# Expert stage two of a transformer: biases added by VectorE in place of bias products on TensorE, and row numbers copied for four slots at once

## The chip, the cores and the metric

The kernel runs on one core of one Trainium2 chip. The metric is the device time of one execution in microseconds (us); lower is better. A core has five engines that run side by side and meet through semaphores: TensorE (PE in the rows; its weight loads are PEld), VectorE (DVE), ScalarE (ACT), GpSimd (POOL) and SyncE (SP, which here only issues DMAs).

## The reference, cut to what matters

There are 32 batches of 128 tokens with 128 features. Two layers of cross-attention and mixture of experts follow one another. The second mixture is the part that changes. Its experts are gated and have biases:

```python
def _expert(x, w1, b1, w3, b3, w2, b2):                # H = 176, E = 8, top 2 of 8
    h = jax.nn.silu((x @ w1 + b1) * (x @ w3 + b3))
    return h @ w2 + b2
...
rw = zeros((T, E)).at[arange(T)[:, None], idx].add(w)  # weights of the two experts chosen
oe = einsum('teh,ehd->ted', silu((x@w1 + b1) * (x@w3 + b3)), w2) + b2
y = einsum('te,ted->td', rw, oe)
z = _expert(xf, sw1, sb1, sw3, sb3, sw2, sb2)          # one expert that every token goes through
return y + z
```

The first mixture (8 experts, 512 hidden features) has no biases.

## The kernel before

**Stages.** Attention of layer 0, experts of layer 0, attention of layer 1, experts of layer 1. Each attention scatters its normalised tokens, with GpSimd's indirect DMAs, into regions of a DRAM tensor `rows`, one region for each expert. Each expert stage then works through tiles of 128 rows: 72 routed tiles in either layer (a tile's expert is read from a map, `emap`, and its place in `rows` from `rowmap`), and in layer 1 also 32 tiles for the expert that all tokens go through, here called shared tiles. In layer 1 the 104 tiles run in the order 26 shared, 72 routed, 6 shared (`SHARED_FIRST` = `FIRST` = 26). The first 22 shared tiles are fitted between the last steps of the attention (`SLOTS_AT`), so that their work stands in each engine's stream where that table puts it.

**One tile of layer 1**, n, by the names in the code:

- `load` (SP) reads 128 rows into buffer n % 8 of `xs`; a routed row carries in its last column the number of the row of `results` to which its output goes.
- `take` (TensorE) transposes the tile, ScalarE copies it to `xsT`.
- `widen` (TensorE) multiplies it with the 352 columns of both up-projections, as fp32, and adds the biases by a second, bf16 product (L1311): a matrix of ones (`three`) times `w["B1"]`, whose first three rows hold the bias split in three bf16 parts and whose other rows are zero.
- `hidden` (VectorE) copies 176 columns out of PSUM (L1267) and multiplies them with the other 176, read from PSUM (L1268).
- ScalarE takes the SiLU (L1216); TensorE turns the result (`turn_hidden`, L1324), ScalarE copies it, TensorE multiplies with the second weights (`narrow`, L1333); VectorE copies the output (`y_copy`, L1275) into buffer n % 8 of `ys`.
- GpSimd scatters a routed tile's output into `results` (`send`, L1181) by the row numbers in `xi`, which `note` (L1174) copies from `xs` beforehand, one tile at a time, so that the buffer of `xs` can be loaded again.

**Order.** Every engine's stream is fixed when the program is built. On TensorE a step n is: `widen(n)`, `take(n+2)`, `turn_hidden(n-1)`, `narrow(n-2)`. On VectorE: `hidden(n)`, `y_copy(n-2)`. An engine waits in its own stream, and all that stands behind waits too. SP's DMAs of all kinds go into one hardware queue.

**The start of the routed tiles.** SP fills the regions' ends (L296), waits until all scatters and fills have landed (`rows_in_place`), and then issues the loads of the routed tiles. After the last routed tile SP waits until all results are stored, and a closing stage (`combine`) reads the two results of each token, weighs and adds them.

Of the kernel before, what the change touches and what calls it, by code (L numbers as in the profile page):

```python
# [14 lines left out]
U32 = mybir.dt.uint32  # L15
# [19 lines left out]
NBP = 128  # L35
NB = -(-(NBE + 2 * D) // NBP) * NBP
SLOTS = 2 * N // 128 + E
# [125 lines left out]
def attention(nc, st, layer, w):  # L163
# [25 lines left out]
    bv = sb("bv", [128, 128])  # L189
    bo = st["parts"][:, NBE + layer * D:NBE + (layer + 1) * D]  # L190

# [839 lines left out]
def experts(nc, st, layer, w, maps_set, x_updated):  # L1031
# [50 lines left out]
    def wait(eng, s, value):  # L1082

        if value > 0:
            eng.wait_ge(s, value)
# [17 lines left out]
    def sent_before(n):  # L1103

        return len([m for m in range(FIRST, min(n, FIRST + SLOTS)) if m % U == n % U])

    def noted_before(n):

        return min(max(n - FIRST, 0), SLOTS)

# [14 lines left out]
    def load(sp, n):  # L1125

        s, i = n % U, routed(n)
        wait(sp, xsT_ready, n - (U - 1))
        if routed(n - U) is not None:
            wait(sp, xi_copied, noted_before(n - U + 1))  # L1130
        if i is not None:
            r = nc.s_assert_within(sp.value_load(rowmap[0:1, i:i + 1]), 0, SHARED - 128,
                                   skip_runtime_bounds_check_because="the map's rows are those of its experts' tiles")
            sp.dma_start(xs[:, s, :], rows[bass.ds(r, 128), :]).then_inc(xs_in[s], 16)
        else:
            r = SHARED + batch_of(n) * 128
            sp.dma_start(xs[:, s, 0:D], rows[r:r + 128, 0:D]).then_inc(xs_in[s], 16)
# [29 lines left out]
    def gpsimd(pool):  # L1167

        def note(n):

            s = n % U
            wait(pool, ys_out[s], 16 * sent_before(n))
            pool.wait_ge(xs_in[s], 16 * (n // U) + 16)
            nc.gpsimd.tensor_tensor(xi[:, s:s + 1], xs[:, s, D:D + 1].bitcast(U32), st["zero"][:, 0:1], ALU.add).then_inc(xi_copied, 1)  # L1174

        def send(n):

            s = n % U
            pool.wait_ge(ys_ready, n + 1)
            pool.wait_ge(xi_copied, noted_before(n + 1))  # L1180
            nc.gpsimd.indirect_dma_start(results[:, :], bass.IndirectOffsetOnAxis(xi[:, s:s + 1], 0), ys[:, s, :], None)\  # L1181
                .then_inc(ys_out[s], 16)

        def take_results(c, half):
            pool.wait_ge(weighted, 2 * c + (half + 1))
            y = [yg[:, k, c * U + half * HU:c * U + (half + 1) * HU, :] for k in range(2)]
            nc.gpsimd.tensor_tensor(y[0], y[0], y[1], ALU.add).then_inc(summed, 1)
            pool.wait_ge(summed, 2 * c + (half + 1))

            pool.wait_ge(ys_ready, slot_of((c + 1) * U - 1) + 1)  # L1190
            xb = x[:, c * U + half * HU:c * U + (half + 1) * HU, :]
            nc.gpsimd.tensor_tensor(xb, xb, y[0], ALU.add).then_inc(x_done, 1)

        note(FIRST)
        for n in range(FIRST, FIRST + SLOTS):
            if n + 1 < FIRST + SLOTS:
                note(n + 1)
            send(n)
        if two:
            for c in range(CH):  # L1200
                take_results(c, 0)
                take_results(c, 1)
# [52 lines left out]
    def vector(dve):  # L1255
# [7 lines left out]

        def hidden(n):
            dve.wait_ge(up_ready, n + 1)

            steps.then(dve, V.tensor_copy(hb[:, n % 2, :], up[n % 2][:, 0:F]))  # L1267
            V.tensor_tensor(hm[:, n % 2, :], hb[:, n % 2, :], up[n % 2][:, F:UW], ALU.mult).then_inc(hb_ready, 1)  # L1268

# [11 lines left out]

        late = 2 if two else 1
        if not two:
            dve.wait_ge(st["weights_in"], st["n_weights"])
            w1_copy(0)
        for n in range(NS + late):
            if two and live(n):
                hidden(n)
            if not two and live(n + 1):
                w1_copy(n + 1)  # L1290
            if live(n - late):
                y_copy(n - late)
            yield n

    def tensor(pe):
        pe.wait_ge(st["weights_in"], st["n_weights"])
        pe.wait_ge(st["bias_in"], 16)

# [6 lines left out]
        def widen(n, e):  # L1305

            pe.wait_ge(xsT_copied, n + 1)
            if two:
                wait(pe, hb_ready, n - 1)
                nc.tensor.matmul(up[n % 2][:, 0:UW], xsT[:, n % 3, :], of_expert(W1, e), start=True, stop=False)  # L1310
                nc.tensor.matmul(up[n % 2][:, 0:UW], three[:, :], of_expert(w["B1"], e), start=False, stop=True).then_inc(up_ready, 1)  # L1311
                return
            pe.wait_ge(w1_copied, n + 1)
            for c in range(FC):
                last = nc.tensor.matmul(hTp[n % 2][:, c, :], w1s[:, n % 2, c * 128:(c + 1) * 128], xsT[:, n % 3, :],  # L1315
                                        start=True, stop=True)
            last.then_inc(hT_ready, 1)
# [42 lines left out]
def build(nc, dram):  # L1360

    with ExitStack() as ctx:
# [3 lines left out]
        def pb(name, shape):  # L1366
# [11 lines left out]
        st["filling"] = dram["filling"]  # L1378
        st["ctxT_dram"], st["n_consts"], st["n_weights"] = dram["ctxT"], 16 * 5 + 4, 16 * 4

# [9 lines left out]
        w1 = {"W1": sb("W1_1", [128, E + 1, 2 * F1]), "W2": sb("W2_1", [128, E + 1, 2, D]),  # L1390
              "B1": parts[:, 0:NBE].rearrange("k (e f) -> k e f", e=E + 1)}

# [17 lines left out]
              "yg": first_w[:, :].rearrange("p (k b d) -> p k b d", k=2, d=D)}  # L1410
        hw = sb("hw", [128, 4 * F1 + 512])
        sh["hb"], sh["hm"] = (hw[:, at:at + 2 * F1].rearrange("p (s f) -> p s f", s=2) for at in (0, 2 * F1))
        sh["h"] = hw[:, 4 * F1:4 * F1 + 512].rearrange("p (s f) -> p s f", s=2)
        sh["w1s"] = sb("w1s", [128, 2, F0])
# [6 lines left out]
                    (first_w[:, half:2 * half], dram["e0_W2"].rearrange("p e c d -> p (e c d)"))]  # L1421
        prefetch += [(w1[k][:], dram[f"e1_{k}"]) for k in ("W1", "W2")]
        for name in ("consts_in", "ident_ready", "weights_in", "maps_ready", "x_out", "bias_split", "bias_out", "bias_in", "h_set"):
            st[name] = ctx.enter_context(nc.semaphore(f"{name}_all"))
# [32 lines left out]
        def _(sp):  # L1457
# [20 lines left out]
            for n in range(8, SHARED_FIRST):  # L1478
                e1["load"](sp, n)
            a1["rows_in_place"](sp)  # L1480
            for g in range(len(GROUPS) - LANES, len(GROUPS)):
                a1["rows_stored"](sp, g)
# [46 lines left out]
def layout(v):  # L1529
# [31 lines left out]
    out["e1_W2"] = w2.reshape(E1 + 1, 2, 128, D).transpose(2, 0, 1, 3)  # L1561
    rest = np.zeros(NB - NBE - 2 * D, np.float32)
    out["e1_B"] = np.concatenate([np.concatenate([f["b1"], f["b3"]], 1).reshape(-1), a["L0_xattn_bo"], a["L1_xattn_o_b"], rest])
    out["e1_B"] = out["e1_B"].reshape(NBP, -1)
    out["e1_gb"] = a["L1_ffn_gate_b"]
# [15 lines left out]
```

## Time and profile before

| | us |
|---|---|
| three runs | 868.33, 869.77, 869.78 (median 869.77) |
| the profiled execution | 865.81 |
| its span in the trace | 864.0 |
| TensorE busy in the span | 736.2 (85%) |
| VectorE busy | 532.0 (62%) |
| GpSimd busy | 521.8 (60%) |
| ScalarE busy | 469.3 (54%) |

The profiled execution is a single one; its span begins and ends with the program's instructions, and 1.8 us of its time lie around it. A share of busy time is a mean over stages with different limits; what bounds a stage is read from that stage alone.

### The profile page before, as it was taken

To read this page: it belongs to the slowest core of one execution; us is meant where nothing else is said; L and a number is where in the kernel's file an instruction comes from. 1 tells how busy PE (TensorE), PEld (TensorE's weight loads), DVE (VectorE), ACT (ScalarE), POOL (GpSimd) and SP (SyncE) were. 2 spreads that over 40 slices of the span, in tenths; PEclk is the share of its full clock that TensorE was granted. 3 is DMA by queue.
4 is the path that set the end of the run, shared out by engine and by line. 5 is a ranking of instruction groups with operands and counts; after the bars stand their busy time and mean duration, and the time that the engine had idled before them with its cause. 6 is when DMAs were issued, how large, how long until landed. Compare 5 with 4: busy or idle time off the path is not lost.

```text
span 864.0 us, 21585 instructions
## 1 busy us (share of the span) xinstructions
PE 736.2 (85%) x7184; PEld 596.2 (69%) x7184; DVE 532.0 (62%) x1634; ACT 469.3 (54%) x1160; POOL 521.8 (60%) x915
## 2 busy tenths in 40 slices
PE   3899999999974999999199999999986889999930
PEld 2667777777653999999167777777764667777730
DVE  3477888778632553333157798899874576666620
ACT  2465665656651434434356667666555556666664
POOL 6243376667753776666544556877764507777745
PEclk9999999999996999999679999999998899999975
DMA  7800000000113222221201101111212222333354
GB/s 207 347 3 2 8 23 21 24 27 21 36 35 104 70 73 73 73 73 51 68 15 33 35 26 54 46 53 37 57 43 65 66 82 78 92 89 88 88 160 141
DMA packets 65760, 58.02 MB, mean 67 GB/s; under 512 B 10611, under 2 KB 58995, under 8 KB 65110
## 3 DMA queue, kind: packets, MB, share of 16 engines
q1 hardware_dynamic: 56822, 38.27, 15.4%
q0 software_dynamic: 8704, 18.11, 6.2%
q8 instruction: 62, 1.02, 0.5%
q10 hardware_dynamic: 128, 0.27, 0.2%
q14 instruction: 44, 0.36, 0.1%
HBM read 34.30 MB, written 24.47 MB: 68 GB/s over the span
## 4 chain that ended last, share of the span: by engine, by line
PE 45%; POOL 18%; DVE 14%; issue 12%; ACT 4%; DMA 2%; POOLq 0%; SPq 0%; DVEq 0%
POOL results L1181 9%; PE ptp L911 7%; PE S L1310 7%; PE ptp L1333 5%; PE M L922 5%; PE S L897 5%; PE S L899 4%; DVE mx L745 3%; DVE pr L746 3%; POOL rows L466 3%; PE S L1324 3%; ACT pT L541 2%; DVE stats L634 2%; PE M L967 2%; POOL xi L1174 2%
## 5 line engine op out<-in xcount | busy, mean ns | idle before, releaser
L541 ACT ACTIVATE pT<-ptp 77x512 f32<-77x512 f32 x256 | 144.6, 589 | 146.0 <-PE ptp L911 145.3
L1181 POOL DMA_INDIRECT results<-early,xi x144 | 147.0, 1021 | 79.6 <-DVE early L1275 74.0
L911 PE MATMUL ptp<-cst,pr 128*77 128x128 f32 x1024 | 148.4, 279 | 16.3 <-ACT pT L541 16.3
L466 POOL DMA_INDIRECT rows<-out_rows,posi x128 | 126.6, 989 | 48.5 <-issue 29.4
L911 PEld LDWEIGHTS ptp<-cst,pr 128*77 128x77 f32 x1024 | 118.1, 149 | 31.3 <-ACT pT L541 31.1
L1211 ACT ACTIVATE early<-S 128x128 f32<-128x128 f32 x176 | 48.6, 276 | 151.7 <-PE S L1303 151.7
L405 POOL TENSOR_TENSOR negm<-zero,mv 128x4 f32<-128x4 f32 x40 | 9.1, 227 | 144.8 <-DVE mv L637 140.0
L745 DVE TENSOR_REDUCE mx<-S 128x16 f32<-128x1232 f32 x64 | 90.9, 1420 | 6.2 <-PE S L899 6.2
L746 DVE TENSOR_TENSOR pr<-S,mx 128x1232 f32<-128x1232 f32 x64 | 92.2, 1441 | 2.2
L1310 PE MATMUL S<-W,early 128*128 (+1 forms) x208 | 82.2, 478 | 0.0
L1315 PE MATMUL S<-early,w1s 128*128 128x128 f32 x576 | 77.9, 279 | 0.6 <-ACT early L1211 0.6
L1333 PE MATMUL S<-first_w,early 128*128 x576 | 76.4, 276 | 1.1 <-DVE early L1275 0.7
L922 PE MATMUL M<-pT,vm 77*32 77x128 f32 x2048 | 75.4, 279 | 0.0
L1315 PEld LDWEIGHTS S<-early,w1s 128*128 128x128 f32 x576 | 71.8, 196 | 0.9 <-ACT early L1211 0.9
L1333 PEld LDWEIGHTS S<-first_w,early 128*128 128x128 f32 x576 | 69.9, 192 | 1.7 <-issue 1.7
L1303 PE MATMUL S<-cst,xs 128*128 128x128 f32 x176 | 49.7, 282 | 20.3 <-DMA xs<-rows 17.7
L1333 PE MATMUL ptp<-W,early 128*128 (+1 forms) x416 | 64.7, 279 | 0.5 <-DVE x_res L1280 0.5
L922 PEld LDWEIGHTS M<-pT,vm 77*32 77x32 f32 x2048 | 48.1, 109 | 20.4 <-issue 10.3
L1275 DVE COPY early<-S 128x128 f32<-128x128 f32 x72 | 21.0, 291 | 65.1 <-PE S L1333 65.1
L897 PE MATMUL S<-kexp,qT 32*128 32x308 f32 x512 | 53.1, 484 | 7.3 <-DVE pr L746 4.2
L1267 DVE COPY hw<-S 128x176 f32<-128x176 f32 x104 | 35.4, 341 | 37.7 <-PE S L1311 37.4
L1333 PEld LDWEIGHTS ptp<-W,early 128*128 128x128 f32 x416 | 56.0, 196 | 0.7 <-ACT early L1223 0.7
(164 smaller groups left out, 1522.3 us busy)
## 6 DMA issues: line engine op xcount, KB each, us to landing
xs<-rows SPq DMA_DIRECT2D x144, 66.0 KB, 1.8
first_w<-in_e_W SPq DMA_DIRECT2D x2, 2048.0 KB, 10.4
swap<-results SPq DMA_DIRECT2D x32, 128.0 KB, 2.2
first_w<-results SPq DMA_DIRECT2D x8, 512.0 KB, 5.1
results<-early,xi POOLq DMA_INDIRECT x144, 2.3
rows<-out_rows,posi POOLq DMA_INDIRECT x128, 2.3
rows<-out_rows SPq DMA_DIRECT2D x32, 64.0 KB, 1.6
xs<-rows SPq DMA_DIRECT2D x32, 64.0 KB
```

What stands on the lines that cost most here:

```text
L466: nc.gpsimd.indirect_dma_start(rows[:, :], bass.IndirectOffsetOnAxis(posi[:, k, n:n + 1], 0), out_rows[:, ring_slot(n), k, :], None).then_ ...
L541: nc.scalar.activation(pT[:, r, :, :], ptp[r % 2][0:TK, :, :], ACT.Exp, scale=SCALE).then_inc(exp_done, 1)
L745: do(V.tensor_reduce(mx[:, :].rearrange("p (g j) -> p g j", g=G), sc, AX.X, ALU.max))
L746: V.tensor_tensor(pr[:, n % 2, :, :].rearrange("p (g j) k -> p g j k", g=G), sc, mx[:, :].rearrange("p (g j) -> p g j", g=G).unsqueeze(3). ...
L897: nc.tensor.matmul(S[:, g, 0:GK], qT[heads, n % 2, :], kexp[heads, n % 2, :, :], start=True, stop=False)
L911: last = nc.tensor.transpose(ptp[r % 2][0:TK, j, :], pr[:, n % 2, r * J + j, :], ident)
L922: last = nc.tensor.matmul(OT[32 * j:32 * j + 32, s * T:(s + 1) * T], vm[:, n % 2, at:at + 32], pT[:, r, j, :], start=(r == 0), stop=(i == ...
L1181: nc.gpsimd.indirect_dma_start(results[:, :], bass.IndirectOffsetOnAxis(xi[:, s:s + 1], 0), ys[:, s, :], None)\
L1303: nc.tensor.transpose(xTp, xs[:, n % U, 0:D], ident).then_inc(xsT_ready, 1)
L1310: nc.tensor.matmul(up[n % 2][:, 0:UW], xsT[:, n % 3, :], of_expert(W1, e), start=True, stop=False)
L1315: last = nc.tensor.matmul(hTp[n % 2][:, c, :], w1s[:, n % 2, c * 128:(c + 1) * 128], xsT[:, n % 3, :], start=True, stop=True)
L1333: last = nc.tensor.matmul(yp, hT[:, n % 2, c, :], w2[:, c, :], start=(c == 0), stop=(c == FC - 1))
```

## The change

**Biases.** The second product of `widen` goes. `hidden` adds the bias instead: VectorE adds all 352 columns, PSUM plus a row of biases that every partition holds in fp32, into `hb`, and then multiplies the two halves of `hb`, both in SBUF. For a routed tile the row of biases is chosen by the tile's expert, so VectorE reads the map for each of the 72 routed tiles.

**Where the biases come from.** The row of the shared expert is loaded at the start of the program. The rows of the 8 routed experts (2816 numbers, sent to all 128 partitions) are put into `out_rows`, which the attention of layer 1 uses until its last scatter; so their DMA stands on SP between `rows_in_place` and the first routed load, and VectorE waits for it at tile 26. The tensor `parts`, which held the split biases, shrinks from 3456 to 256 columns and keeps the output biases of the attentions.

**Row numbers.** `note` copies the row numbers of up to four tiles in one instruction, at tiles whose number is divisible by four (and at the first routed one). This holds for both layers.

```diff
@@ of the loads (experts.load) and of GpSimd (experts.gpsimd)
-    def noted_before(n):
-
-        return min(max(n - FIRST, 0), SLOTS)
+    notes = sorted({FIRST, FIRST + SLOTS} | {n for n in range(FIRST, FIRST + SLOTS) if n % 4 == 0})
+
+    def note_of(n):
+
+        return [i for i, first in enumerate(notes[:-1]) if first <= n < notes[i + 1]][0]
...
-            wait(sp, xi_copied, noted_before(n - U + 1))
+            sp.wait_ge(xi_copied, note_of(n - U) + 1)
...
-        def note(n):
-
-            s = n % U
-            wait(pool, ys_out[s], 16 * sent_before(n))
-            pool.wait_ge(xs_in[s], 16 * (n // U) + 16)
-            nc.gpsimd.tensor_tensor(xi[:, s:s + 1], xs[:, s, D:D + 1].bitcast(U32), st["zero"][:, 0:1], ALU.add).then_inc(xi_copied, 1)
+        def note(i):
+
+            first, size = notes[i], notes[i + 1] - notes[i]
+            s = first % U
+            for n in range(first, first + size):
+                wait(pool, ys_out[n % U], 16 * sent_before(n))
+                pool.wait_ge(xs_in[n % U], 16 * (n // U) + 16)
+            nc.gpsimd.tensor_tensor(xi[:, s:s + size], xs[:, s:s + size, D].bitcast(U32), st["zero"][:, 0:size], ALU.add)\
+                .then_inc(xi_copied, 1)
...
-        note(FIRST)
         for n in range(FIRST, FIRST + SLOTS):
-            if n + 1 < FIRST + SLOTS:
-                note(n + 1)
+            if n in notes:
+                note(notes.index(n))
             send(n)
@@ of VectorE (experts.vector)
         def hidden(n):
+            b1 = w["shared_B1"][:, :] if routed(n) is None else of_expert(w["B1"], expert(dve, n))
             dve.wait_ge(up_ready, n + 1)
-
-            steps.then(dve, V.tensor_copy(hb[:, n % 2, :], up[n % 2][:, 0:F]))
-            V.tensor_tensor(hm[:, n % 2, :], hb[:, n % 2, :], up[n % 2][:, F:UW], ALU.mult).then_inc(hb_ready, 1)
+            steps.then(dve, V.tensor_tensor(hb[:, n % 2, :], up[n % 2][:, 0:UW], b1, ALU.add))
+            V.tensor_tensor(hm[:, n % 2, :], hb[:, n % 2, 0:F], hb[:, n % 2, F:UW], ALU.mult).then_inc(hb_ready, 1)
...
+            if two and n == FIRST:
+                maps_set(dve)
+                dve.wait_ge(st["bias_in"], 16 * 2)
@@ of TensorE (experts.tensor)
-                nc.tensor.matmul(up[n % 2][:, 0:UW], xsT[:, n % 3, :], of_expert(W1, e), start=True, stop=False)
-                nc.tensor.matmul(up[n % 2][:, 0:UW], three[:, :], of_expert(w["B1"], e), start=False, stop=True).then_inc(up_ready, 1)
+                nc.tensor.matmul(up[n % 2][:, 0:UW], xsT[:, n % 3, :], of_expert(W1, e), start=True, stop=True).then_inc(up_ready, 1)
@@ of build
-              "B1": parts[:, 0:NBE].rearrange("k (e f) -> k e f", e=E + 1)}
+              "B1": st["out_rows"][:, :, :, :].rearrange("p r k d -> p (r k d)")[:, 0:NBE - 2 * F1].rearrange("p (e f) -> p e f", e=E),
+              "shared_B1": sb("shared_b1", [128, 2 * F1])}
...
             a1["rows_in_place"](sp)
+            sp.dma_start(w1["B1"], dram["e1_B1"][0:NBE - 2 * F1].rearrange("(e f) -> e f", e=E).partition_broadcast(128))\
+                .then_inc(st["bias_in"], 16)
```

The streams at three places, as the build lists them; a row names the line, the operation, what is written and read with its size, and the semaphores that it waits for. ISA is an operation on the engine's registers, by which an address is put together; TENSOR_LOAD reads a number from the map into a register.

TensorE in a routed tile before, from one `widen` to the `narrow` of the same step (`S` is PSUM, `W_1` the weights, `parts` the split biases, `hw` the hidden rows):

```order
L1310 ISA [waits hb_ready_e1,xsT_copied_e1]
L1310 MATMUL S<-W_1,early 128x352
L1311 ISA
L1311 MATMUL S<-parts,three 128x352
L1303 MATMUL S<-cst,xs 128x128 [waits xsT_copied_e1,xs_in3_e1]
L1116 TENSOR_LOAD emap
L1324 MATMUL S<-cst,hw 128x128 [waits hT_copied_e1,h_ready_e1]
L1324 MATMUL S<-cst,hw 128x128
L1333 ISA [waits ys_ready_e1,hT_copied_e1]
L1333 MATMUL ptp<-W_1,early 128x128
```

The same place after the change:

```order
L1316 ISA [waits hb_ready_e1,xsT_copied_e1]
L1316 MATMUL S<-W_1,early 128x352
L1309 MATMUL S<-cst,xs 128x128 [waits xsT_copied_e1,xs_in3_e1]
L1118 TENSOR_LOAD emap
L1329 MATMUL S<-cst,hw 128x128 [waits hT_copied_e1,h_ready_e1]
L1329 MATMUL S<-cst,hw 128x128
L1338 ISA [waits ys_ready_e1,hT_copied_e1]
L1338 MATMUL ptp<-W_1,early 128x128
```

One product and one register operation are gone; the order of the rest stands.

VectorE in a routed tile before, from one `y_copy` to the next (`hw` holds `hb` and `hm`, `early` holds `ys`):

```order
L1275 COPY early<-ptp 128x128 [waits yp_ready_e1,ys_out1_6]
L1267 COPY hw<-S 128x176 [waits up_ready_e1]
L1268 TENSOR_TENSOR hw<-hw,S 128x176 [waits dve_step_e1]
L1275 COPY early<-ptp 128x128 [waits yp_ready_e1,ys_out1_7]
L1267 COPY hw<-S 128x176 [waits up_ready_e1]
```

And after:

```order
L1279 COPY early<-ptp 128x128 [waits yp_ready_e1,ys_out1_6]
L1118 TENSOR_LOAD emap
L1271 ISA [waits up_ready_e1]
L1271 TENSOR_TENSOR hw<-S,out_rows 128x352
L1272 TENSOR_TENSOR hw<-hw 128x176 [waits dve_step_e1]
L1279 COPY early<-ptp 128x128 [waits yp_ready_e1,ys_out1_7]
```

A read of the map and a register operation stand between one tile's output copy and the next tile's sum, and it is the register operation, not the sum, that waits for TensorE's product.

SP before, from the last fill of a region's end to the first routed load:

```order
L294 TENSOR_LOAD fill
L296 ISA
L296 DMA rows<-in_filling 16x9504
L1132 TENSOR_LOAD rowmap [waits shared_out1_1,maps_done_1,shared_out2_1,filled_1,shared_out3_1,scattered1_0,shared_out0_1,scattered1_3,xsT_ready_e1,scattered1_2,scattered1_1]
L1134 ISA
L1134 DMA xs<-rows 128x132
```

And after:

```order
L296 DMA rows<-in_filling 16x9504
L1488 DMA out_rows<-in_e_B 128x2816 [waits scattered1_0,filled_1,scattered1_3,maps_done_1,scattered1_2,scattered1_1]
L1134 TENSOR_LOAD rowmap [waits shared_out0_1,shared_out3_1,xsT_ready_e1,shared_out2_1,shared_out1_1]
L1136 ISA
L1136 DMA xs<-rows 128x132
```

The load of the biases has come in between, behind the waits for the scatters and fills and ahead of the first routed load.

## Rows read from the trace of the kernel before

**Rows 1.** Busy us by stretch: PE, PEld, DVE, ACT, POOL; then PEclk, DMA share, GB/s

```profile
24.00:34.00 10.00, 7.08 (x55) 5.32 (x53) 4.70 (x11) 4.98 (x12) 2.78 (x8) 1.00 0.99 423
272.00:415.00 143.00, 139.12 (x1222) 138.33 (x1222) 58.66 (x161) 56.05 (x143) 90.50 (x143) 0.98 0.24 67
712.00:822.00 110.00, 110.00 (x728) 87.47 (x727) 70.35 (x219) 69.19 (x219) 83.48 (x141) 1.00 0.31 87
```

**Rows 2.** The chain that ended last, 760.6 to 762.3 us (start, us, what)

```profile
760.69 0.45 PE ptp L1333 x4
761.14 0.59 PE S L1310 x2
761.73 0.15 PE S L1311
761.88 0.11 PE S L1303
761.99 0.22 PE S L1324 x2
```

**Rows 3.** Timeline of one routed tile (start, us, engine, line; idle before and its releaser)

```profile
760.98 0.76 PE L1310 MATMUL S<-W,early 128*128 x2
761.57 0.31 PE L1311 MATMUL S<-parts,three 128*128 x1
761.92 0.34 DVE L1267 COPY hw<-S 128x176 f32<-128x176 f32 x1 [0.38 <-PE S L1311]
762.29 0.34 DVE L1268 TENSOR_TENSOR hw<-hw,S 128x176 f32<-128x176 f32 x1
762.67 0.35 ACT L1216 ACTIVATE hw<-hw 128x176 f32<-128x176 f32 x1
762.76 0.29 DVE L1275 COPY early<-ptp 128x128 f32<-128x128 f32 x1
...
763.33 0.98 POOL L1181 DMA_INDIRECT results<-early,xi  x1 [0.31 <-DVE early L1275]
763.35 0.38 PE L1324 MATMUL S<-cst,hw 128*128 128x128 f32 x2
```

**Rows 4.** Timeline where TensorE waits for the SiLU (a last shared tile)

```profile
828.21 0.44 PE L1324 MATMUL S<-cst,hw 128*128 128x128 f32 x2 [0.52 <-ACT hw L1216]
...
828.49 0.61 PE L1333 MATMUL ptp<-W,early 128*128 128x128 f32 x4
```

**Rows 5.** Groups of instructions by line and shape (busy us, mean ns | idle before)

```profile
L746 DVE TENSOR_TENSOR pr<-S,mx 128x1232 f32<-128x1232 f32 x64 | 92.2, 1441 | 2.2
...
L1268 DVE TENSOR_TENSOR hw<-hw,S 128x176 f32<-128x176 f32 x104 | 35.0, 337 | 3.5
```

**Rows 6.** VectorE's map reads and weight copies, layer 0 (ns min/median/max, first and last start)

```profile
L1116 DVEq TENSOR_LOAD <-emap x72: 299/368/556, 262.7 to 407.1; - x72
...
L1262 DVEq FUSED_REGOPS  x72: 57/57/65, 263.3 to 407.5; - x72
L1262 DVE COPY w1s<-first_w x72: 419/427/493, 263.4 to 407.6; 128x512 f32 x72
```

**Rows 7.** Timeline around the first routed load and the first routed transpose

```profile
704.88 2.01 SPq L1134 DMA_DIRECT2D xs<-rows  x3
...
706.69 0.14 PEld L1303 LDWEIGHTS S<-cst,xs 128*128 128x128 f32 x1 [0.35 <-DMA xs<-rows]
```

**Rows 8.** DMA issues: count, KB each, us to landing

```profile
first_w<-results SPq DMA_DIRECT2D x8, 512.0 KB, 5.1
```

**Rows 9.** Timeline of TensorE at the end of an idle stretch

```profile
679.31 0.69 PE L1324 MATMUL S<-cst,hw 128*128 128x128 f32 x2 [2.80 <-ACT hw L1216]
```

**Rows 10.** The 3.4 us behind it, columns as in Rows 1

```profile
679.20:682.60 3.40, 3.29 (x12) 2.55 (x13) 0.99 (x4) 0.88 (x5) 1.73 (x3) 0.50 0.13 45
```

**Rows 11.** Timeline of layer 0: GpSimd's scatter and a VectorE product of two SBUF operands

```profile
123.04 1.06 POOL L466 DMA_INDIRECT rows<-out_rows,posi  x1 [0.17 <-issue]
...
123.48 0.23 DVE L703 TENSOR_TENSOR posk<-oh,pos 128x64 f32<-128x64 f32 x1
```

More of the change, by code:

```diff
@@ L35 @@
 NBP = 128
-NB = -(-(NBE + 2 * D) // NBP) * NBP
+NB = 2 * D
 SLOTS = 2 * N // 128 + E
@@ L189, in attention @@
     bv = sb("bv", [128, 128])
-    bo = st["parts"][:, NBE + layer * D:NBE + (layer + 1) * D]
+    bo = st["parts"][:, layer * D:(layer + 1) * D]
     kT, vs, pr, pT, ctxT = sh["kT"], sh["vs"], sh["pr"], sh["pT"], sh["ctxT"]
@@ L1179, in send @@
             pool.wait_ge(ys_ready, n + 1)
-            pool.wait_ge(xi_copied, noted_before(n + 1))
+            pool.wait_ge(xi_copied, note_of(n) + 1)
             nc.gpsimd.indirect_dma_start(results[:, :], bass.IndirectOffsetOnAxis(xi[:, s:s + 1], 0), ys[:, s, :], None)\
@@ L1282, in vector @@
         late = 2 if two else 1
+        dve.wait_ge(st["weights_in"], st["n_weights"])
         if not two:
-            dve.wait_ge(st["weights_in"], st["n_weights"])
             w1_copy(0)
         for n in range(NS + late):
+            if two and n == FIRST:
+                maps_set(dve)
+                dve.wait_ge(st["bias_in"], 16 * 2)
             if two and live(n):
@@ L1296, in tensor @@
         pe.wait_ge(st["weights_in"], st["n_weights"])
-        pe.wait_ge(st["bias_in"], 16)
         def take(n):
@@ L1378, in build @@
         st["filling"] = dram["filling"]
-        st["ctxT_dram"], st["n_consts"], st["n_weights"] = dram["ctxT"], 16 * 5 + 4, 16 * 4
+        st["ctxT_dram"], st["n_consts"], st["n_weights"] = dram["ctxT"], 16 * 5 + 4, 16 * 5
         parts = sb("parts", [128, NB], BF16)
@@ L1410, in build @@
               "yg": first_w[:, :].rearrange("p (k b d) -> p k b d", k=2, d=D)}
-        hw = sb("hw", [128, 4 * F1 + 512])
-        sh["hb"], sh["hm"] = (hw[:, at:at + 2 * F1].rearrange("p (s f) -> p s f", s=2) for at in (0, 2 * F1))
-        sh["h"] = hw[:, 4 * F1:4 * F1 + 512].rearrange("p (s f) -> p s f", s=2)
+        hw = sb("hw", [128, 6 * F1 + 512])
+        sh["hb"], sh["hm"] = (hw[:, at:end].rearrange("p (s f) -> p s f", s=2) for at, end in ((0, 4 * F1), (4 * F1, 6 * F1)))
+        sh["h"] = hw[:, 6 * F1:6 * F1 + 512].rearrange("p (s f) -> p s f", s=2)
         sh["w1s"] = sb("w1s", [128, 2, F0])
@@ L1422, in build @@
         prefetch += [(w1[k][:], dram[f"e1_{k}"]) for k in ("W1", "W2")]
+        prefetch += [(w1["shared_B1"][:, :], dram["e1_B1"][NBE - 2 * F1:NBE].partition_broadcast(128))]
         for name in ("consts_in", "ident_ready", "weights_in", "maps_ready", "x_out", "bias_split", "bias_out", "bias_in", "h_set"):
@@ L1561, in layout @@
     out["e1_W2"] = w2.reshape(E1 + 1, 2, 128, D).transpose(2, 0, 1, 3)
-    rest = np.zeros(NB - NBE - 2 * D, np.float32)
-    out["e1_B"] = np.concatenate([np.concatenate([f["b1"], f["b3"]], 1).reshape(-1), a["L0_xattn_bo"], a["L1_xattn_o_b"], rest])
-    out["e1_B"] = out["e1_B"].reshape(NBP, -1)
+    out["e1_B1"] = np.concatenate([f["b1"], f["b3"]], 1).reshape(-1)
+    out["e1_B"] = np.concatenate([a["L0_xattn_bo"], a["L1_xattn_o_b"]]).reshape(NBP, -1)
     out["e1_gb"] = a["L1_ffn_gate_b"]
```

## The prediction

> **What bounds the kernel now.** I read the busy times by stretch first, then the chain that ended last, then the timeline along that chain. In the routed tiles of layer 1 TensorE is busy 110.00 of 110 us, in those of layer 0 139.12 of 143 [rows 1]. The chain agrees: through a whole routed tile of layer 1 it lies on TensorE alone, 0.45 (narrow) + 0.59 (widen) + 0.15 (bias) + 0.11 (take) + 0.22 (turn) = 1.52 us [rows 2]. Mark that the chain gives the bias product 0.15, while the timeline gives it 0.31 [rows 3]: the instruction lasts 0.31 from start to end, but the next one starts 0.15 later. Only the 0.15 is TensorE's time. The 72 routed tiles cost 72 x 1.52 = 109 us, and the closing stage waits for the last of them.
>
> The timeline also shows what lies just under TensorE. The tile whose widen starts at 760.98 has its SiLU done at 762.67 + 0.35 = 763.02, and TensorE turns it at 763.35 [rows 3]: 0.33 us of slack. VectorE waits 0.38 us for each product [rows 3].
>
> **Routed tile, TensorE alone.** Without the bias product its own work is 1.52 - 0.15 = 1.37 us. If nothing else bound, 72 x 0.15 = 10.8 us would go.
>
> **Routed tile, the chain through VectorE.** I count from the start of widen(n) in the changed kernel, with prices from [rows 3] where no other group is named. The product ends at 0.76. VectorE reacts 0.04 later (bias 761.57 + 0.31 = 761.88, copy 761.92). Now the register operation stands first: from its start to that of the instruction behind it took 0.10 in layer 0 (263.3 to 263.4, 407.5 to 407.6) [rows 6]. Then the sum of 352 columns, of which no row exists: 176 columns with one operand in PSUM take 337 ns and 1232 take 1441 [rows 5], 1.05 ns per column, so 0.52. Gap 0.03, product of 176 columns 0.33 (by the same rows 0.34; I take the two SBUF operands as no slower), gap 0.04, SiLU 0.35, and 0.05 to TensorE. The turn of tile n can start at 0.76 + 0.04 + 0.10 + 0.52 + 0.03 + 0.33 + 0.04 + 0.35 + 0.05 = 2.22. In TensorE's stream the narrow and then widen(n+2) follow it: a turn that came late was 0.28 before its narrow (828.21 to 828.49) [rows 4], and a narrow takes 0.45 [rows 2]. So widen(n+2) starts at 2.22 + 0.28 + 0.45 = 2.95. That spans two tiles: 1.475 us each. This is more than TensorE's 1.37, so the chain binds, and the tile loses only 0.04 of the 0.15. TensorE's own register operations behind a late turn can no longer run ahead; up to 0.06 for two tiles, as an estimate from the 0.05 and 0.04 gaps above. I take **1.49 us, a gain of 0.03 x 72 = 2.2 us**. Before, the same count gives 2.82 for two tiles (the bias 0.14 more, no register operation, 0.34 in place of 0.52), under 2 x 1.52, as the slack says.
>
> The bounds: without the register operation and with everything overlapped as for a shared tile, (2.95 - 0.10) / 2 = 1.42, a gain of 7 us. On the other side the map read. It took 299 to 556 ns, median 368 [rows 6], and stands behind y_copy. A loop on VectorE alone is sum 0.52 + 0.03 + product 0.33 + 0.04, then the read, 0.03 and 0.10: 1.35 with the shortest read, 1.42 with the median, 1.61 with the longest. Normally it is hidden under VectorE's 0.38 wait; if reads near the longest are common, the tile is slower than before by up to 0.09, 6.5 us in all.
>
> **The load of the biases.** 128 x 2816 x 4 bytes = 1.44 MB, issued where the first routed load stood. In the trace TensorE already waits for that load: issued at 704.88, its data let the transpose start at 706.69, after 0.35 of idle [rows 7]. So any delay of it reaches TensorE in full, and nothing covers it: the tiles before 26 are done. Large loads ran at 423 GB/s [rows 1]: 1.44 MB / 423 = 3.4 us. The bias load needs no number from the map first, so it can be issued some 0.5 earlier (a map read 0.37 and a register operation 0.10 [rows 6]); behind it come the routed load's own 128 x 132 x 4 bytes, 0.2 at the same rate. That load lands 3.4 + 0.2 - 0.5 = **3.1 us later**. Bounds: 2.7 if the issue and the start of the data hide more; 4.2 at the rate of the nearest slow rows, two loads of 512 KB that land in 5.1 us [rows 8], 1.05 MB in 5.1 - 1.8 (the landing of the small load [rows 7]) = 318 GB/s, 4.5 us. The Trainium skill (DMA: Bandwidth & Descriptors, Specifications) gives a core about 358 GB/s from HBM; by that the transfer would be an estimated 4.0 us and the delay 3.7. The trace's 423 GB/s over 10 us is above it.
>
> VectorE's new wait for the biases at tile 26 adds nothing: y_copy(24) is queued behind it, but the biases land ahead of the rows that TensorE needs to go on.
>
> **TensorE's clock.** After an idle stretch of 2.80 us TensorE was granted half its clock (0.50, 1.2 GHz) over the next 3.4 us [rows 9, 10]. The new stall is about as long. Where it falls so, 3.4 us at half speed are 1.7 us of work lost; TensorE then is the bound, so nearly all of it shows. I take **1.4** (0 to 1.7).
>
> **The shared tiles ahead.** They need no register operation: 1.42 against 1.52. Five of them stand between the last ranks and the sums that SP's fills wait for: -0.5. Where VectorE's longer sum lies in the attention's last chains it costs 0.18 once: +0.2. Together **-0.3** (-1 to +1). Tiles 22 to 25 gain nothing, since TensorE would wait for the load anyway; the six last shared tiles lie beside the closing stage's loads.
>
> **Row numbers.** 144 small copies become 37. GpSimd has room: it waits 0.31 for VectorE in every tile [rows 3]. A group's eight waits come at once, and its first send is late by some tenths; it catches up in the next three tiles, and eight output buffers lie in between. A load of `xs` can be released one send later than before; it still has some five tiles, 7 us, until it is needed and lands in 1.8 [rows 7]. In layer 0 TensorE is the bound [rows 1]. I price all of it at 0; if that cover were gone, a late load would cost at most its 1.8 us at each of 18 groups, and nothing points to that. The smaller bias tensor at the start lies beside input loads: 0.
>
> **The sum.** -0.3 + 3.1 + 1.4 - 2.2 = **+2.0 us**. The profiled execution took 865.81 (864.0 in the span): 867.8. It lies 4.0 under the median of the runs, 869.77; against that I forecast **871.8**. About 0.2%, 1.7 us, is what a measurement of this kernel can tell from no change.
>
> **The rivals** (times against the median)
> 1. *Faster: the chain does not bind.* If sum, product and SiLU overlap TensorE better than counted, the tile falls towards 1.37. The point that decides is 1.46: there 72 x 0.06 = 4.3 us make up for the load and the clock. At 1.42: -7.2 + 4.2 = -3.0, 866.8; at 1.37: -10.8 + 4.2 = -6.6, 863.2. For it speaks that the late turn was only seen in a drained pipeline [rows 4]; against it the addition above. Chance 0.24.
> 2. *The map read binds.* Tile 1.56: +2.9 + 4.2 = +7.1, 876.9. For it speaks the longest read, against it the median. Chance 0.14.
> 3. *The biases' load is hidden,* because the scatters or fills let SP go earlier or the routed load overtakes it: -2.2 - 0.3 = -2.5, 867.3. Against it stands the 0.35 wait [rows 7]. Chance 0.12.
> 4. *The product of two SBUF operands waits for GpSimd.* If it had to wait for the end of a running scatter (0.98 long, 0.57 behind the start of y_copy [rows 3]), it would be some 0.37 late, two tiles 3.32: 72 x 0.14 = +10, with the load +14, 884. In the trace such a product began 0.44 into a scatter of 1.06 and took 0.23 [rows 11]: not held. Chance 0.05. The Trainium skill (SBUF — State Buffer, Who interferes with whom) states the rule behind this: a tensor_tensor with both inputs in SBUF and a GpSimd operation that reads SBUF exclude each other for a whole instruction. By it the kernel would end near 884; for scatters the trace differs.
>
> **How the numbers follow.** My forecast, tile 1.45 to 1.53 with the stall exposed, has 0.45 and by itself spans 869.9 to 874. Slower by over 0.2%: 0.27 of it and rivals 2 and 4 nearly whole, 0.45. Faster: rival 1 but for 0.04, and two thirds of rival 3, 0.28. Same: 0.27. The range of 865.0 to 877.5 leaves out the deep part of rival 1 and the upper part of 2 and 4.
>
> **What would show it.** In the changed profile: the sum near 0.52 and the product near 0.33; a wait of VectorE for TensorE of nearly nothing in place of 0.38; TensorE waiting for ScalarE before turn_hidden, and busy less than the whole stretch; the first routed transpose waiting some 3 us for its load, and half a clock behind it. I am wrong if routed tiles follow each other at 1.37 to 1.45 or over 1.53, or if that transpose does not wait.

## The result and the profile after

The changed kernel takes 870.98 us (median of 33 runs), the kernel before 868.46 in the same session (33 runs): a ratio of 1.0025, 95% interval 1.0016 to 1.0033. It is slower by 0.25%, 2.2 us (1.4 to 2.9). The profiled execution took 869.97 with a span of 868.1; single executions of either kernel spread over 5 to 6 us, so the two spans (868.1 and 864.0) differ by more than the medians do. The forecast was +2.0 us.

**The routed tile.** First the busy times of the same stretch as in [rows 1], then the chain that ended last over two tiles (start, us, what), as in [rows 2].

```profile
712.00:822.00 110.00, 109.70 (x646) 79.78 (x647) 78.79 (x212) 70.58 (x215) 67.88 (x85) 0.97 0.28 84
```

```profile
757.11 0.47 PE ptp L1338 x4
757.58 0.59 PE S L1316 x2
758.17 0.11 PE S L1309
758.28 0.41 PE S L1329 x2
758.70 0.48 PE ptp L1338 x4
759.17 0.59 PE S L1316 x2
759.76 0.11 PE S L1309
759.88 0.22 PE S L1329 x2
760.10 0.47 PE ptp L1338 x4
```

The 0.15 of the bias product is gone. In its place `turn_hidden` (L1329) takes 0.41 in one tile and 0.22 in the next: tiles alternate between 1.59 and 1.40. The busy share of PE hides this (109.70 of 110), because the profile models the ends of matmuls; the weight loads (PEld) show the wait. In the timeline of one tile, where [rows 3] has the tile before, the bracket at the end gives the idle time before the instruction and what ended it:

```profile
757.42 0.76 PE L1316 MATMUL S<-W,early 128*128 x2
758.32 0.52 DVE L1271 TENSOR_TENSOR hw<-S,out_rows 128x352 f32<-128x352 f32 x1 [0.30 <-PE S L1316]
758.88 0.34 DVE L1272 TENSOR_TENSOR hw<-hw 128x176 f32<-128x176 f32 x1
759.25 0.35 ACT L1220 ACTIVATE hw<-hw 128x176 f32<-128x176 f32 x1
759.65 0.20 PEld L1329 LDWEIGHTS S<-cst,hw 128*128 128x128 f32 x2 [0.21 <-ACT hw L1220]
759.93 0.64 PE L1338 MATMUL ptp<-W,early 128*128 x4
760.40 0.76 PE L1316 MATMUL S<-W,early 128*128 x2
```

From one `widen` through sum, product, SiLU, turn and narrow to the `widen` after next: 760.40 - 757.42 = 2.98 us for two tiles. Over the whole stage the view of the output copies' line gives 72 copies (ns min/median/max, then first and last start), here before (L1275) and after (L1279):

```profile
L1275 DVE COPY early<-ptp x72: 290/291/293, 714.1 to 821.9; 128x128 f32<-128x128 f32 x72
L1279 DVE COPY early<-ptp x72: 280/291/293, 721.9 to 828.4; 128x128 f32<-128x128 f32 x72
```

From the first copy to the last it is 106.5 us, 106.5 / 71 = 1.50 us for each tile; before, it was 107.8 us, 1.52 for each. So the stage became 1.3 us shorter. In the table below the tile is worked out in this way.

**The start of the routed tiles.** The timeline there, beside [rows 7]:

```profile
705.54 0.34 SPq L1488 DMA_DIRECT2D out_rows<-in_e_B  x1
...
706.50 9.82 SPq L1136 DMA_DIRECT2D xs<-rows  x10
...
712.15 0.18 PEld L1309 LDWEIGHTS S<-cst,xs 128*128 128x128 f32 x1 [5.10 <-DMA xs<-rows]
712.15 0.47 PE L1309 MATMUL S<-cst,xs 128*128 128x128 f32 x1 [4.54 <-DMA xs<-rows]
```

and by stretch (columns as in [rows 1]):

```profile
707.40:711.40 4.00, 0.21 (x1) 0.00 (x0) 0.88 (x3) 0.05 (x1) 0.00 (x0) 0.95 0.98 338
711.00:717.83 6.83, 5.68 (x19) 4.21 (x20) 1.44 (x4) 1.82 (x6) 0.19 (x1) 0.50 0.36 98
```

By its weight loads, as in [rows 7], TensorE waits 5.10 us for the first routed load, where it waited 0.35 (the row of the matmul itself gives 4.54), while the biases come in at 338 GB/s. Behind the wait it works at half its clock (0.50, 1.2 GHz) from 712.15 to 717.83.

**The closing stage**, which the diff does not touch, became shorter. The last scatter, before (L1181) and after (L1186):

```profile
822.51 0.96 POOL L1181 DMA_INDIRECT results<-early,xi  x1 [0.54 <-DVE early L1275]
829.12 0.96 POOL L1186 DMA_INDIRECT results<-early,xi  x1 [0.30 <-issue]
```

Before, it is 41.5 us from there to the end of the span at 864.0; after, 39.0 us to the end at 868.1. The loads of 512 KB land in 4.4 us, where [rows 8] has 5.1:

```profile
first_w<-results SPq DMA_DIRECT2D x8, 512.0 KB, 4.4
```

### The profile page after: what moved, and what is told of

Same layout as the page of the kernel before. It is cut to its first block, busy times and chain, and to the rows that moved or that the text cites. A ratio compares the mean times of both kernels' runs of the same rounds, so it can differ in the third digit from the quotient of the medians.

```text
span 868.1 us, 21352 instructions
## 1 busy us (share of the span) xinstructions
PE 735.6 (85%) x7080; PEld 585.9 (67%) x7080; DVE 545.5 (63%) x1634; ACT 473.3 (55%) x1160; POOL 500.8 (58%) x808
## 4 chain that ended last, share of the span: by engine, by line
PE 41%; POOL 17%; DVE 14%; issue 14%; ACT 4%; DMA 3%; SPq 1%; POOLq 1%; DVEq 0%; ACTq 0%
POOL results L1186 10%; PE ptp L911 7%; PE M L922 5%; PE S L897 5%; PE S L1316 5%; PE S L899 4%; PE ptp L1338 4%; DVE mx L745 3%; DVE pr L746 3%; PE S L1329 3%; ACT pT L541 2%; DVE stats L634 2%; PE M L967 2%; POOL rows L466 2%; PE M L930 1%
## 5 line engine op out<-in xcount | busy, mean ns | idle before, releaser
L1186 POOL DMA_INDIRECT results<-early,xi x144 | 149.1, 1035 | 101.5 <-DVE early L1279 84.4
L1338 PE MATMUL ptp<-W,early 128*128 (+1 forms) x416 | 67.8, 287 | 0.5 <-DVE x_res L1284 0.5
L1279 DVE COPY early<-S 128x128 f32<-128x128 f32 x72 | 21.0, 291 | 69.1 <-PE S L1338 69.1
L1329 PE MATMUL S<-cst,hw 128*128 128x128 f32 x208 | 45.1, 300 | 10.8 <-ACT hw L1220 10.6
```

The lines of the kernel that those rows point to most:

```text
L1329: last = nc.tensor.transpose(hTp[0][:, c, :], h[:, n % 2, c * 128:(c + 1) * 128], ident)
L1338: last = nc.tensor.matmul(yp, hT[:, n % 2, c, :], w2[:, c, :], start=(c == 0), stop=(c == FC - 1))
```

## The experiments

All ratios are against the kernel before, in runs on the same chip (where its median was 867.8 to 869.1). "Tile" is from the output copies, "end" is the time from the start of the last scatter to the end of the span in the profiled execution.

| kernel | median us | ratio (95%) | tile | end |
|---|---|---|---|---|
| before | 868.46 | 1 | 1.52 | 41.5 |
| the change | 870.98 | 1.0025 (1.0016 to 1.0033) | 1.50 | 39.0 |
| b1_early | 865.32 | 0.9959 (0.9940 to 0.9978) | 1.50 | 38.8 |
| load_only | 875.00 | 1.0074 (1.0052 to 1.0096) | 1.52 | 42.1 |
| notes_only | 868.45 | 0.9997 (0.9983 to 1.0012) | 1.52 | 41.3 |
| b1_early_single | 864.74 | 0.9957 (0.9942 to 0.9972) | 1.51 | 38.8 |
| before_aligned | 867.12 | 0.9980 (0.9965 to 0.9994) | 1.52 | 39.7 |
| aligned_dram | 867.68 | 0.9975 (0.9959 to 0.9991) | 1.52 | 40.0 |
| after_old_sb | 872.85 | 1.0046 (1.0029 to 1.0064) | 1.50 | 41.0 |
| no_bias_single | 855.77 | 0.9849 (0.9826 to 0.9873) | 1.38 | 40.8 |
| static_row | 862.15 | 0.9922 (0.9902 to 0.9942) | 1.45 | 39.0 |
| swap | 865.21 | 0.9948 (0.9929 to 0.9967) | 1.51 | 39.1 |
| late3 | 865.62 | 0.9960 (0.9945 to 0.9975) | 1.51 | 39.4 |
| two_yp | 855.19 | 0.9866 (0.9842 to 0.9889) | 1.39 | 39.0 |

### The load of the biases

**b1_early**, against the changed kernel:

```diff
-              "B1": st["out_rows"][...][:, 0:NBE - 2 * F1]...
+              "B1": first_w[:, 0:NBE - 2 * F1]...
@@ SP
             a1["rows_in_place"](sp)
-            sp.dma_start(w1["B1"], ...)
@@ SP, among the steps k of layer 1's attention
+                if k == 10:
+                    sp.dma_start(w1["B1"], ...)
```

> The changed kernel, but the biases of the routed experts go into the buffer of layer 0's weights, which is idle in layer 1, and are loaded in the middle of layer 1's attention. Theory (the load is exposed): TensorE waits for the first routed load 0.3 to 0.7 us in place of 4.54, and the 5.7 us of work at half clock behind it are gone: 4.2 + 2.8 = 7.0 us less than the changed kernel's 871.0, so 864.0. By the sizes of the prediction (3.1 + 1.4) it would be 866.5. Rival (the early load gets in the way of the attention's own transfers, or the closing stage takes the gain back): 869 or more. Tiles stay at 1.50 us in all of them.

Measured 0.9959: 5.7 us less than the changed kernel. The median of 865.32 lies between the two sizes expected, 864.0 and 866.5. The first routed transpose waits 0.41 us:

```profile
708.23 0.14 PEld L1309 LDWEIGHTS S<-cst,xs 128*128 128x128 f32 x1 [0.41 <-DMA xs<-rows]
```

and the stretch behind it, 708 to 722, runs at full clock:

```profile
708.00:722.00 14.00, 13.85 (x84) 9.91 (x82) 9.99 (x28) 9.12 (x28) 4.27 (x6) 1.00 0.26 69
```

**load_only**, against the kernel before:

```diff
             a1["rows_in_place"](sp)
+            sp.dma_start(st["out_rows"][...][:, 0:8 * 352], dram["e1_load"].partition_broadcast(128)).then_inc(st["bias_in"], 16)
...
+            if two and n == FIRST:
+                maps_set(dve)
+                dve.wait_ge(st["bias_in"], 16 * 2)
```

> The kernel before, with the load of 1.44 MB and VectorE's wait for it added at the place where the change has them; its numbers are not used, the bias products stay. Theory: the stall and the half clock come back whole, 7.0 us over the kernel before's 868.5, so 875.5; by the prediction's sizes 873.0. Rival (the stall in the changed kernel comes from its new map reads or longer sums): 868.5, no stall.

Measured 1.0074, 6.4 us slower (4.5 to 8.3). The median of 875.00 is near the theory's 875.5; the 873.0 of the prediction's sizes is at the edge of the interval. Nothing of the new VectorE work is in this kernel, and the stall is there:

```profile
712.94 0.18 PEld L1306 LDWEIGHTS S<-cst,xs 128*128 128x128 f32 x1 [4.44 <-DMA xs<-rows]
```

```profile
711.40:714.80 3.40, 1.86 (x8) 1.60 (x9) 0.00 (x0) 0.90 (x3) 0.38 (x2) 0.68 0.69 205
714.80:718.20 3.40, 3.40 (x20) 2.39 (x20) 1.53 (x5) 1.22 (x5) 0.00 (x0) 0.82 0.16 36
```

The granted clock of 0.68 and 0.82 means 0.64 and 0.36 of these stretches at half, 3.4 us together, so at most 1.7 us of work lost. In the changed kernel's execution TensorE worked for 5.7 us at half, so at most 2.8 us were lost. A third execution with this load, that of after_old_sb below, waited 4.74 us by its weight loads and then had 3.4 us at half (0.56 and 0.58 of two stretches of 3 us):

```profile
711.00:714.00 3.00, 1.80 (x8) 1.65 (x9) 0.00 (x0) 0.90 (x3) 0.19 (x1) 0.72 0.63 177
714.00:717.00 3.00, 3.00 (x15) 2.13 (x14) 1.45 (x4) 0.92 (x3) 0.00 (x0) 0.71 0.11 30
```

So the load costs a stall of 4.1 to 4.75 us (4.44 or 5.10, less the 0.35 of before) and up to 1.7 to 2.8 us by the clock. Taking the load away (5.7 us) and adding it alone (6.4 us) show it from both sides.

### The row numbers

**notes_only** is the kernel before with the new `note` of the diff above, and **b1_early_single** is b1_early with the old one.

> The kernel before, with the row numbers copied for four tiles at once in both layers and nothing else. Theory: TensorE sets the pace with 1.52 us for each tile, so no change, 868.5 (within 0.7). Rival (GpSimd's own loop of 1.52 us set the pace): tiles under 1.52 and 1 to 6 us faster. Second rival (loads are released later and come late): 1 to 4 us slower, TensorE waiting for xs in the routed tiles.

> As b1_early, but with the row numbers copied tile by tile as before. Theory (a scatter's 0.98, a copy's 0.20 with 0.03 ahead of it, and 0.30 to issue the next scatter make a loop of 1.51 us on GpSimd): sends follow each other at 1.51 to 1.52 us and not at 1.50, their lag behind the output copies grows over the 72 tiles, and the kernel is 0.8 to 1.5 us slower than b1_early. Rival (the 0.31 that the profile puts down to a wait for VectorE is room that GpSimd has, as the prediction said): sends at 1.50, same time as b1_early.

Measured 0.9997, and 0.9957 beside b1_early's 0.9959: the grouping does nothing that can be measured, with either form of the biases. The theory of a loop of 1.51 us on GpSimd falls: with single copies of row numbers the scatters started 0.28 us behind their output copies from the first tile to the last (up to 1.07 behind between 780 and 800 us, and back at 0.28 by 808), so no lag stayed; the kernel before has the same bulge. Grouped copies even left b1_early's last scatter 1.25 us behind its output copy, where single ones left 0.28.

Where GpSimd is behind, the grouped form shows its own pace, here in the changed kernel from the first scatter of one group to the first of the next:

```profile
804.47 0.98 POOL L1186 DMA_INDIRECT results<-early,xi  x1 [0.76 <-POOL xi L1178]
...
810.24 1.01 POOL L1186 DMA_INDIRECT results<-early,xi  x1 [0.76 <-POOL xi L1178]
```

That is 5.77 us for four scatters, 1.44 each, since 0.76 us pass between the group's copy and its first scatter. Single copies kept up with 1.37 (no_bias_single below). Under tiles of 1.50 the grouping is hidden: in the changed kernel the chain that ended last lies on GpSimd from 798 us to the last scatter, but b1_early_single, where it stays on TensorE, takes the same time as b1_early. Under tiles of 1.37 it would set the pace, by this count; no run has tried it.

### The tile

**no_bias_single** is the kernel before without the bias products; it leaves the biases of the second experts out.

```diff
-... of_expert(W1, e), start=True, stop=False)
-                nc.tensor.matmul(up[n % 2][:, 0:UW], three[:, :], of_expert(w["B1"], e), start=False, stop=True).then_inc(up_ready, 1)
+... of_expert(W1, e), start=True, stop=True).then_inc(up_ready, 1)
```

> The kernel before with the bias products left out and nothing put in their place (the biases of the second experts are missing from its output). Theory: TensorE's own work of 1.37 us sets the pace of the output copies, 1.37 to 1.40; GpSimd, with a row number copied for each tile, cannot follow: 0.96 + 0.03 + 0.20 + 0.30 = 1.49 from send to send, the lag grows to some 8 us, and the kernel ends only 72 x 0.03 = 2 us earlier, 866.3. Rival (GpSimd has room, as the prediction had it): sends at 1.37 too, 72 x 0.15 = 10.8 us earlier, 857.6.

Measured 0.9849, 13.1 us faster; the 10.8 us of the rival were for the routed tiles alone, and the shared tiles lose the product too (their part was not measured by itself). Output copies come at 1.38, the 1.37 that the prediction gave to TensorE alone, and the scatters follow. Copy of a row number and scatter of two tiles in its timeline:

```profile
759.92 0.20 POOL L1174 TENSOR_TENSOR xi<-xs,zero 128x1 uint32<-128x1 uint32 x1
...
760.30 0.98 POOL L1181 DMA_INDIRECT results<-early,xi  x1 [0.18 <-POOL xi L1174]
...
761.31 0.20 POOL L1174 TENSOR_TENSOR xi<-xs,zero 128x1 uint32<-128x1 uint32 x1
...
761.67 0.98 POOL L1181 DMA_INDIRECT results<-early,xi  x1 [0.16 <-POOL xi L1174]
```

The gap of 0.31 ahead of a scatter [rows 3] is 0.16 here: 1.37 from scatter to scatter, and each still starts 0.28 behind its output copy. My 1.49 added up gaps that were partly waiting, so the theory of GpSimd as a bound fell here too.

**static_row** is b1_early with a fixed row of biases, so it leaves out the choice by expert.

```diff
-            b1 = ... if routed(n) is None else of_expert(w["B1"], expert(dve, n))
+            b1 = ... if routed(n) is None else w["B1"][:, 0, :]
```

> As b1_early, but VectorE adds the biases of expert 0 for every routed tile, so that it reads no map and puts no address together (the choice of the bias is left out). Theory (the chain over VectorE sets the pace): two tiles take 2.99 - 0.10 = 2.89 us, 1.445 each, and the kernel is 72 x 0.05 = 3.6 us faster than b1_early, 861.7. Rival (TensorE with its own register operations, or GpSimd, sets the 1.50): tiles stay at 1.50 and the time at 865.

Measured 0.9922: 3.2 us less than b1_early, tiles at 1.45, as expected from the chain without the 0.10 of the register operation. So this chain sets the pace. The run takes the map read away too; that the read alone does not bind is shown by two_yp below, which keeps it and runs at 1.37.

**swap** exchanges two steps on TensorE in b1_early, and **late3** (from b1_early_single) puts `narrow` another step back:

```diff
+            if live(n - late):
+                narrow(n - late, of.pop(n - late))
             if two and live(n - 1):
                 turn_hidden(n - 1)
-            if live(n - late):
-                narrow(n - late, of.pop(n - late))
@@ late3 only, on TensorE and VectorE
-        late = 2 if two else 1
+        late = 3 if two else 1
```

> As b1_early, but on TensorE narrow(n-2) stands ahead of turn_hidden(n-1) in place of behind it, so that the SiLU has 0.45 us more. Theory (the chain over VectorE and the SiLU sets the pace): the wait of turn_hidden goes, tiles come at 1.37 to 1.42, bounded by TensorE's own work or by VectorE's loop; scatters with grouped copies come at 1.435, so the kernel is 72 x 0.06 = 4.5 us faster than b1_early, 861. Rival (VectorE's map read or the work on TensorE sets 1.50): no change, 865.

> As b1_early_single, but narrow stands ahead of turn_hidden as in swap and is a step later besides: widen(n), take(n+2), narrow(n-3), turn_hidden(n-1). In swap narrow(n-2) came 0.98 us after the turn of the same tile, held by the copy between them (0.38) and its register operation, and the turn behind it made the loop of 1.51. Theory (with both waits out of the way only TensorE's own 1.37 is left, or VectorE's loop of sum, product, copy and map read, 1.37 to 1.42): tiles at 1.37 to 1.42, one step more at the end, so 72 x 0.1 - 1.4 = 5.8 us faster than b1_early_single, 859 (858 to 862). Rival (the map read and the register operation on VectorE bind at 1.50, the second rival of the prediction): 865 to 867.

Both theories failed: the tiles stay at 1.51, and the times at b1_early's. The turn no longer waits for the SiLU, but something else had taken its place. In late3 (its narrow is L1334, its output copy L1275) the timeline shows:

```profile
760.95 0.28 DVE L1275 COPY early<-ptp 128x128 f32<-128x128 f32 x1
...
761.48 0.52 PEld L1334 LDWEIGHTS ptp<-W,early 128*128 128x128 f32 x4 [0.37 <-issue]
```

```profile
762.38 0.28 DVE L1275 COPY early<-ptp 128x128 f32<-128x128 f32 x1
...
762.90 0.41 PEld L1334 LDWEIGHTS ptp<-W,early 128*128 128x128 f32 x3 [0.22 <-issue]
```

Each narrow begins 0.24 to 0.25 us after the end of an output copy, and that copy stands on VectorE behind sum and product. `narrow` writes the one PSUM buffer that the copy reads. The profile names no engine for the wait ("issue"), so this needed a run of its own.

**two_yp** is late3 with two such buffers:

```diff
-... yp = ..., sh["ptp"][0][:, 0, :]
+... yp = ..., [sh["ptp"][i][:, 0, :] for i in range(2)]
-            wait(pe, ys_ready, n)
+            wait(pe, ys_ready, n - 1 if two else n)
```

> As late3, but narrow writes to two PSUM buffers in turn, so that it no longer waits for the output copy of the tile ahead. In late3 each narrow began 0.24 to 0.25 us after the end of such a copy, which stands on VectorE behind sum and product. Theory (that copy took the SiLU's place as the end of the chain over VectorE): tiles at 1.37 to 1.42 now, 72 x 0.10 = 7 us faster than late3's 865.6, 858 to 860. Rival (the map read and the register operation on VectorE, or TensorE's own map reads, bind): 1.50 and 865.

Measured 0.9866: some 12 us less than the kernel before, 8 less than late3. The chain is TensorE's alone:

```profile
757.83 0.59 PE S L1312 x2
758.42 0.11 PE S L1305
758.53 0.45 PE ptp L1334 x4
758.98 0.22 PE S L1325 x2
759.20 0.59 PE S L1312 x2
```

From `widen` to `widen` (757.83 to 759.20) it is 1.37 us; over the stage the copies come at 1.39, within the 1.37 to 1.42 expected, and the kernel is a few us faster than the 858 to 860 expected. This version beats both kernels. It has the biases on VectorE, loaded early, and the old `note`.

### The closing stage

In layer 1 the closing loads go to `first_w`. As the tensors ahead of it shrank, its start in each partition moved from 66496 (192 past a multiple of 256 bytes) to 59648 (a multiple of 256). **before_aligned** puts 64 unused bytes ahead of it in the kernel before, **aligned_dram** also moves the DRAM tensors to where the change has them, and **after_old_sb** puts 192 bytes ahead of it in the changed kernel:

```diff
+        sb("spare", [128, 16])      # before_aligned, aligned_dram; after_old_sb: [128, 48]
         first_w = sb("first_w", [128, 2 * E * F0])
```

> The kernel before, with an unused buffer of 64 bytes placed ahead of the buffer of the closing stage's loads, so that this one begins at a multiple of 256 bytes in each partition, as it does in the changed kernel (59648), and not 192 past one, as before (66496). Nothing else. Seen so far: from the last scatter to the end the three kernels with the old place took 41.3 to 42.1 us, the three with the new place 38.8 to 39.0. Theory (the place decides): loads of 512 KB land in 4.4 us and not in 5.1, the stretch takes 39 us, and the kernel 866.0. Rival (something else of the change shortens that stretch): 868.4 and 41.3 or more.

> As before_aligned, and the tensors in DRAM (rows, results) also lie where the changed kernel has them, 20480 bytes lower than before; nothing else. before_aligned took 39.7 us from the last scatter to the end, the old place 41.3 to 42.1, the changed kernel 39.0. Theory (the place in SBUF is the main part, that in DRAM the rest): 39.0, loads landing in 4.4 us, and the kernel 866.4. Rival (the place in DRAM does nothing, 39.7 was within the spread): 39.7, 867.1.

> The changed kernel, with an unused buffer of 192 bytes ahead of the buffer of the closing stage's loads, so that it begins 192 bytes past a multiple of 256, as before. Theory (that place gave back some 1.7 to 2.4 us): the stretch from the last scatter to the end goes from 39.0 to 41 us, and the kernel from 871.0 to 872.9. Rival (the place does nothing): 39.0 and 871.0.

The start in SBUF counts: 0.9980 for before_aligned, 1.7 us (0.5 to 3.0), and 1.0046 against 1.0025 for after_old_sb, 1.8 us the other way (the two intervals overlap a little, so its size is loose). The ends of the profiled executions moved with it, 41.5 to 39.7 and 39.0 to 41.0. The place in DRAM does nothing (aligned_dram 0.9975, its end at 40.0). Of the changed kernel with the old start:

```profile
first_w<-results SPq DMA_DIRECT2D x8, 512.0 KB, 4.8
```

By the end of the profiled executions the five kernels with the old start took 40.8 to 42.1 us, the nine with the new one 38.8 to 40.0. That the two aligned forms of the kernel before stay at 39.7 and 40.0, and not at 39.0, is left open. The unused bytes also move every buffer behind `first_w`; the closing stage's own transfers touch only `first_w` and `x_res`, which lies ahead of it, so these others are ruled out by argument and not by a run. The Trainium skill (DMA: Bandwidth & Descriptors, How a descriptor splits into AXI transactions) states that a descriptor which does not start at a multiple of 256 bytes begins with a transaction from the boundary below, whose unused bytes still cost beats (steps of 32 bytes on the bus). It speaks of bytes fetched, and here the written side moved: these loads write rows of 512 bytes, the runs agree in sign, and no run shows that this is the reason.

## Why the prediction was right, and where only in its sum

The forecast of +2.0 us stands against +2.2. Its terms were less good than that, and that they met so closely was luck.

1. **The tile: mechanism right, size slightly off.** The chain was counted at 2.95 us for two tiles, taken as 1.49 a tile for register operations on TensorE, and measured at 2.98: 0.90 from `widen` to the sum (counted 0.76 + 0.04 + 0.10), the turn 2.23 after the `widen` (2.22), the narrow 0.28 later (0.28). The sum takes 524 ns, the product 344. Two tiles in the steady stretch are the 2 x 1.49 forecast; over the whole stage the tile is 1.50, a gain of 1.3 us in place of 2.2. static_row shows that the chain over VectorE binds, no_bias_single and two_yp that TensorE alone would take 1.37. So rival 1 is out at 1.50. Rival 2 is out too: two_yp has the same map reads on VectorE and runs at 1.37. In the changed kernel VectorE is idle for 0.30 to 0.34 us ahead of most sums, 0.10 of it the register operation. The prediction named nearly nothing here as the sign to look for, and that was wrong by its own count: 1.49 less sum, product, output copy and gaps (0.52 + 0.03 + 0.33 + 0.04 + 0.29) leaves 0.28. Rival 4 is out with the product at 344 ns.
2. **The load: under-sized.** The step that took 423 GB/s for 1.44 MB failed. The transfer ran at 338, near the 318 of the slow rows [rows 8], which the prediction had only as a bound. TensorE waited 5.10 - 0.35 = 4.75 us longer in the changed kernel and 4.44 - 0.35 = 4.1 in load_only, not 3.1: about the upper bound of 4.2, or over it. By the Trainium skill's 358 GB/s (DMA: Bandwidth & Descriptors, Specifications) the delay would have been an estimated 3.7; the 338 measured for this load is closer to that than to 423. The direction (nothing covers this load) is shown by b1_early and load_only; rival 3 is out.
3. **The clock: there, and in one execution longer.** TensorE worked at half speed for 5.7 us in the changed kernel (at most 2.8 us lost), for at most 3.4 in load_only and in after_old_sb (1.7 lost); the prediction had 1.4, at most 1.7, from a stretch of 3.4. The longest wait belongs to the longest piece, but three executions do not make a rule. Load and clock together: +4.5 predicted, +6.4 (4.5 to 8.3) in load_only, 5.7 in b1_early.
4. **The row numbers: 0, as priced.** notes_only shows it.
5. **Missing: the place of a buffer.** The prediction followed the instructions and not the addresses, and priced the closing stage at nothing. It gave back 1.8 us by after_old_sb.

With the measured terms: 6.4 - 1.3 - 1.8 - 0.3 (the shared tiles, as predicted, not tested alone) = +3.0, or +2.3 with b1_early's 5.7 for the load; the result is +2.2 (1.4 to 2.9). The forecast was close because load and clock under-sized by 1.2 to 1.9 us, and a gain of 1.8 us that it did not see, cancelled. That TensorE would be seen busy less than the whole stretch was no good sign to name: the view shows 109.70 of 110, and the wait stands in the rows of its weight loads.

## What to carry to other kernels

When work leaves the engine that binds, count the loop through the other engines over as many tiles as there are buffers, and then every wait that stands on the same engine: here two reorderings gave nothing until the output copy had a buffer of its own, and then 8 us came at once. A new load belongs where nothing waits for the queue, and a buffer that is idle by then is worth the search: the same bytes cost some 6 us in one place and nothing that shows in the other. After an edit that changes sizes, compare the stages that it did not touch, and the addresses of their buffers.

## What the runs showed of the hardware that was not expected

- The start of an SBUF buffer is worth 1.7 us (0.5 to 3.0) in the kernel before and some 1.8 us in the changed one: eight loads of 512 KB in rows of 512 bytes landed in 5.0 to 5.1 us (kernel before, notes_only, load_only) or 4.7 to 4.8 (no_bias_single, after_old_sb) at 192 bytes past a multiple of 256, and in 4.3 to 4.5 (the change and its variants) or 4.7 to 4.8 (the kernel before, aligned) at a multiple of it. The landing times alone do not separate the two starts; the time from the last scatter to the end does (40.8 to 42.1 us against 38.8 to 40.0).
- A short idle time ahead of an instruction need not be room, nor need it be fixed: GpSimd's 0.31 ahead of a scatter shrank to 0.16 when scatters came closer.
- A wait that the profile files under "issue" was a wait for another engine's copy (late3); two_yp shows it by taking the cause away.
